# Tokenizer re-planned: query chain by halves, keys two pairs ahead, variance finished in PSUM

### Which function is being tuned?

```python
scale = c ** (-0.5)
x = features.reshape(b, c, h, s, w, s)
reduce_feats = x.mean((3, 5)).reshape(b, c, hw).transpose(0, 2, 1)
unf = x.transpose(0, 1, 2, 4, 3, 5).reshape(b, c, hw, n).transpose(0, 2, 3, 1)
q = _ln(reduce_feats, ln_q_w, ln_q_b) @ Wq.T          # one query a patch
kv = _ln(unf, ln_kv_w, ln_kv_b) @ Wkv.T               # a key and a value a pixel
attn = softmax(einsum('bhpd,bhpnd->bhpn', q * scale, k))   # 8 heads, over 16 pixels
aggre = einsum('bhpn,bhpnd->bhpd', attn, v)
return reduce_feats + aggre @ proj_w.T + proj_b
```

### What does the change do?

Everything is in the tokenizer. The query chain runs twice for each pair, on halves of 128 patches; its steps stand at other chunks, some of them in the next loop step. The query's weights are scaled by the layer norm's weight once at the start, which replaces `qa`, and the centred query is copied to SBUF (`qcs`). Keys are two pairs ahead in all eight chunks (before, seven chunks two ahead and one chunk one ahead). The squared mean is taken off the mean square by one more 128x512 matmul, which adds minus the identity times it to the PSUM bank; ScalarE then reads PSUM with its Relu. Adding the pooled base to the projected token is one more matmul with the identity, and ScalarE copies the token out instead of VectorE adding it. GpSimd's two row sums of the first half of the next pair move to chunks 6 and 7, each of its pixel sums moves behind by one chunk, and `first_rows`, `second_rows` and `columns` are the steps of its former pooling. The last two of the eight transfers that spread the softmax weights are issued behind the load of the second half of the pixels. The core of the diff:

```diff
     k.add("ident", eye)
+    k.add("minus", -eye)
...
-    PROJ = QUERY
+    PROJ = MEAN
...
                 if j == 0 and there(a):
-                    pool.wait_ge(x_in[sa][0], loads)
-                    pool.wait_ge(S["base"], past(a - 3))
-                    pool.wait_ge(S["qc"], past(a - 3))
-                    first_rows(a, sa, 0)
-                if j == 1 and there(a):
-                    pool_rest(a, sa, 0)
+                    columns(a, sa, 0)
                 if j == 2 and there(a):
-                    pool.wait_ge(x_in[sa][1], loads)
-                    first_rows(a, sa, 1)
+                    first_rows(a, sa, 1, loads)
...
                 if j == 4 and there(a):
-                    pool_rest(a, sa, 1)
-                if there(n):
-                    add_pixels(n, j)
+                    second_rows(a, 1)
+                    columns(a, sa, 1)
+                if j == 6 and there(a + 1):
+                    first_rows(a + 1, s, 0, 16 * (i + 2))
+                if j == 7 and there(a + 1):
+                    second_rows(a + 1, 0)
+                if j == 0:
+                    if there(n - 1):
+                        add_pixels(n - 1, NCH - 1)
+                elif there(n):
+                    add_pixels(n, j - 1)
...
+                    pe.wait_ge(S["tok"], a - 4)
...
             if h == 0:
-                pe.wait_ge(S["varq"], a)
+                pe.wait_ge(S["low0"], a)
...
                 last = mm(ps[32 * g:32 * g + 32, VAR, :], K("var_sel")[:, 32 * h:32 * h + 32], sq[:, g * CH:(g + 1) * CH],
-                          start=(h == 0), stop=(h == 1))
+                          start=(h == 0), stop=False)
...
+        def minus_square(a):
+            pe.wait_ge(S["mean2"], a + 1)
+            mm(ps[:, VAR, :], K("minus"), mean2[:, :], start=False, stop=True).then_inc(S["varq"], 1)
...
-        def project(n):
+        def query_centre(a, s, h):
+            pe.wait_ge(S["pooled"], 2 * a + h + 1)
+            pe.wait_ge(S["qr"], 2 * a + h)
+            at = s * TOK + h * HT
+            mm(ps[:, QUERY, h * HT:(h + 1) * HT], K("centre"), pooled[:, at:at + HT]).then_inc(S["qc"], 1)
+        def query_variance(a, h):
+            pe.wait_ge(S["qsq"], 2 * a + h + 1)
+            pe.wait_ge(S["qcs"], 2 * a + h + 1)
+            pe.wait_ge(S["qs"], 2 * a + h)
+            mm(ps[:, QUERY, TOK + h * HT:TOK + (h + 1) * HT], K("mean"), qsq[:, h * HT:(h + 1) * HT]).then_inc(S["qv"], 1)
+        def query_linear(a, h):
+            pe.wait_ge(S["qn"], 2 * a + h + 1)
+            pe.wait_ge(S["qcs"], 2 * a + h + 2 if not isinstance(a, int) else min(2 * a + h + 2, 2 * NP))
+            mm(ps[:, QUERY, TOK + h * HT:TOK + (h + 1) * HT], wqs[:, :], qn[:, h * HT:(h + 1) * HT]).then_inc(S["qq"], 1)
+        def project(n, s):
             pe.wait_ge(S["zred"], n * NCH + NCH)
-            pe.wait_ge(S["qs"], n + 4 if not isinstance(n, int) else min(n + 4, NP))
-            mm(ps[:, PROJ, 0:TOK], W("tok_wp"), z[:, :]).then_inc(S["pj"], 1)
+            pe.wait_ge(S["base"], n + 1)
+            pe.wait_ge(S["tok"], n)
+            pe.wait_ge(S["mean2"], n + 5 if not isinstance(n, int) else min(n + 5, NP))
+            p = s % 2
+            mm(ps[:, PROJ, 0:TOK], W("tok_wp"), z[:, p * TOK:(p + 1) * TOK], start=True, stop=False)
+            mm(ps[:, PROJ, 0:TOK], K("ident"), base[:, p * TOK:(p + 1) * TOK], start=False, stop=True).then_inc(S["pj"], 1)
...
-            m, ms, c = keyed(n, s, j)
+            m, ms = n + 2, (s + 2) % NX
...
                 keys_and_values(n, s, j)
-                if j == 0 and there(a):
+                if j == 0 and there(n + 1):
+                    score_mm(n + 1, 1)
+                if j == 1 and there(a):
+                    query_centre(a, sa, 0)
                     mean_mm(a, sa, 0, loads)
-                if j == SHIFT and there(n + 1):
-                    score_mm(n + 1, 1)
                 if j == 2:
-                    if there(n - 1):
-                        project(n - 1)
+                    if there(a - 1):
+                        query_linear(a - 1, 1)
...
                 if j == 3 and there(a):
+                    query_variance(a, 0)
+                if j == 4 and there(a):
...
                 if j == 5:
+                    if there(a):
+                        query_centre(a, sa, 1)
...
                         score_mm(n + 2, 0)
+                if j == 6:
                     if there(a):
-                        pe.wait_ge(S["pooled"], 2 * a + 2)
-                        pe.wait_ge(S["qs"], a)
-                        if there(n - 1):
-                            pe.wait_ge(S["tok"], n)
-                        mm(ps[:, QUERY, 0:TOK], K("centre"), pooled[:, sa * TOK:(sa + 1) * TOK]).then_inc(S["qc"], 1)
-                if j == 6 and there(a):
-                    pe.wait_ge(S["qsq"], a + 1)
-                    mm(ps[:, QUERY, TOK:2 * TOK], K("mean"), qsq[:, :]).then_inc(S["qv"], 1)
+                        query_linear(a, 0)
+                    if there(n - 1):
+                        project(n - 1, s - 1)
+                if j == 7 and there(a):
+                    query_variance(a, 1)
                     var_mm(a, 1)
-                if j == 7 and there(a):
-                    pe.wait_ge(S["qa"], a + 1)
-                    mm(ps[:, QUERY, TOK:2 * TOK], W("tok_wq"), qa[:, :]).then_inc(S["qq"], 1)
+                    minus_square(a)
...
             act.wait_ge(S["varq"], m + 1)
-            A(r, r, ACT.Relu).then_inc(S["low0"], 1)
+            act.wait_ge(S["er"], past(m - 1))
+            act.wait_ge(S["s1"], past(m - 1))
+            n = STRIDE * IMG
+            for k in range(CH // n):
+                at = (s % 2) * CH + k * n
+                v = rstd[:, at:at + n].rearrange("p (w i j) -> p w i j", i=STRIDE, w=SIDE, j=STRIDE)
+                last = A(v, by_patch(ps[:, VAR, :], k), ACT.Relu)
+            last.then_inc(S["low0"], 1)
...
+        def query_square(a, h):
+            act.wait_ge(S["qc"], 2 * a + h + 1)
+            act.wait_ge(S["qv"], past(2 * a + h - 1))
+            act.wait_ge(S["qn"], past(2 * a + h - 1))
+            A(qsq[:, h * HT:(h + 1) * HT], ps[:, QUERY, h * HT:(h + 1) * HT], ACT.Square, scale=1.0 / PX).then_inc(S["qsq"], 1)
+            A(qc[:, h * HT:(h + 1) * HT], ps[:, QUERY, h * HT:(h + 1) * HT], ACT.Copy).then_inc(S["qcs"], 1)
+        def query_rstd(a, h):
+            act.wait_ge(S["qv"], 2 * a + h + 1)
+            act.wait_ge(S["qq"], past(2 * a + h - 1))
+            A(qr[:, h * HT:(h + 1) * HT], ps[:, QUERY, TOK + h * HT:TOK + (h + 1) * HT], ACT.Abs_reciprocal_sqrt, bias=K("eps"))\
+                .then_inc(S["qr"], 1)
...
+        def query_out(a, s, h):
+            act.wait_ge(S["qq"], 2 * a + h + 1)
             act.wait_ge(S["kq"], past((a - 1) * NCH))
...
+            at = (s % 2) * TOK + h * HT
+            A(qs[:, at:at + HT], ps[:, QUERY, TOK + h * HT:TOK + (h + 1) * HT], ACT.Identity, bias=bq, scale=float(C) ** -0.5)\
+                .then_inc(S["qs"], 1)
+        def token(n, i, s):
+            act.wait_ge(S["pj"], n + 1)
+            A(H[:, bass.ds(i * (NX * TOK) + s * TOK, TOK)], ps[:, PROJ, 0:TOK], ACT.Copy).then_inc(S["tok"], 1)
...
             loads = 16 * (i + (s + AHEAD) // NX + 1)
+            if there(a - 1):
+                query_rstd(a - 1, 1)
+                rstd_of(a - 1, (sa - 1) % NX)
...
                 squares(a, sa, 0, loads)
-            if there(n):
-                base_of(n, s)
...
             if there(a):
+                query_square(a, 0)
+            if there(a - 1):
+                query_out(a - 1, (sa - 1) % NX, 1)
+            if there(a):
                 squares(a, sa, 1, loads)
+                query_rstd(a, 0)
                 mean_square(a)
-                query_square(a)
-                query_rstd(a)
-            if there(n + 2):
-                rstd_of(n + 2, (s + 2) % NX)
             if there(a):
-                query(a, sa)
+                query_square(a, 1)
+            if there(n):
+                base_of(n, s)
+            if there(n - 1):
+                token(n - 1, i, s - 1)
+            if there(a):
+                query_out(a, sa, 0)
...
+        V.tensor_scalar(wqs[:, :], W("tok_wq"), lnq16, None, ALU.mult).then_inc(S["prep_dve"], 1)
+        def query_norm(a, h):
+            dve.wait_ge(S["qr"], 2 * a + h + 1)
+            dve.wait_ge(S["qcs"], 2 * a + h + 1)
+            V.tensor_tensor(qn[:, h * HT:(h + 1) * HT], qc[:, h * HT:(h + 1) * HT], qr[:, h * HT:(h + 1) * HT], ALU.mult)\
+                .then_inc(S["qn"], 1)
...
-        def token(n, i, s):
-            dve.wait_ge(S["pj"], n + 1)
-            dve.wait_ge(S["base"], n + 1)
-            p = s % 2
-            V.tensor_tensor(H[:, bass.ds(i * (NX * TOK) + s * TOK, TOK)], ps[:, PROJ, 0:TOK], base[:, p * TOK:(p + 1) * TOK], ALU.add)\
-                .then_inc(S["tok"], 1)
...
-        def variance(a, s):
-            dve.wait_ge(S["var"], 2 * a + 2)
```

(196 more changed lines are left out.)

4 lines of the change are left out of this document (1 added, 3 removed).

### What did one profiled run look like?

How to read it: one execution, slowest core, us unless ns; L and a number is a source line. 1 busy time by engine, 2 the same in 40 slices (tenths; PEclk the granted TensorE clock), 3 DMA queues, 4 the chain that set the end, 5 groups by cost and what they waited for, 6 DMA issues and landing times. The chain is left out here.

```text
span 2486.7 us, 39176 instructions
## 1 busy us (share of the span) xinstructions
PE 2024.7 (81%) x12588; PEld 944.7 (38%) x12604; DVE 1736.4 (70%) x3816; ACT 1360.5 (55%) x2426; POOL 604.3 (24%) x631
## 2 busy tenths in 40 slices
PE   6777777877777788887777678777779999999997
PEld 2222222222223565655444445555522222223232
DVE  2777678777688555555799765675667877777776
ACT  4444444444443577776677656656535555555553
POOL 5666667767675000000000001101100000000000
PEclk9988899899899789989899979989779999999999
DMA  4656565666655100000000100000000000000000
GB/s 186 185 170 186 175 183 175 186 191 186 194 164 141 25 1 0 0 0 0 1 0 0 26 1 1 0 0 0 1 0 5 5 8 4 8 8 4 8 5 13
DMA packets 72599, 152.20 MB, mean 61 GB/s; under 512 B 25168, under 2 KB 27216, under 8 KB 64080
## 3 DMA queue, kind: packets, MB, share of 16 engines
q1 hardware_dynamic: 72528, 151.30, 20.5%
HBM read 138.69 MB, written 12.58 MB: 61 GB/s over the span
## 5 line engine op out<-in xcount | busy, mean ns | idle before, releaser
L1860 DVE SCALAR_TENSOR_TENSOR mo_hid<-psum,mo_nb,mo_gbs 128x1024 f32<-128x1024 f32 x256 | 328.2, 1282 | 138.9 <-ACT mo_gbs L1729 98.2
L1729 ACT ACTIVATE mo_gbs<-psum 128x1024 f32<-128x1024 f32 x256 | 261.0, 1020 | 226.7 <-PE psum L1632 226.7
L254 PE MATMUL psum<-tok_x,tok_wkc 64*64 64x256 f32 x2048 | 303.8, 421 | 19.5 <-DVE tok_zp L623 18.8
L609 DVE TENSOR_TENSOR tok_kq<-psum,tok_qs 128x512 f32<-128x512 f32 x256 | 175.7, 686 | 194.6 <-PE psum L254 194.2
L254 PE MATMUL psum<-tok_x,tok_wvc 64*64 64x256 f32 x2048 | 303.4, 421 | 5.6 <-DVE tok_zp L623 5.6
L1647 PE MATMUL psum<-mo_hid,mo_w2c 128*64 128x512 f32 x1024 | 276.6, 618 | 7.5 <-DVE mo_hid L1860 5.3
L1641 PE MATMUL psum<-mo_hs,mo_stage 64*128 64x512 f32 x1024 | 264.1, 594 | 0.3 <-DVE mo_dsel L1915 0.3
L1381 POOL TENSOR_TENSOR ho_mr<-ho_vps,ho_tab 128x256 f32<-128x256 f32 x32 | 23.2, 726 | 927.0 <-ACT ho_vps L1330 926.9
L364 POOL TENSOR_TENSOR tok_zh<-tok_zp 128x256 f32<-128x256 f32 x256 | 194.2, 760 | 222.4 <-DVE tok_zp L623 222.4
L254 PEld LDWEIGHTS psum<-tok_x,tok_wkc 64*64 64x64 f32 x2048 | 134.8, 143 | 242.5 <-issue 209.0
L623 DVE TENSOR_TENSOR tok_zp<-psum,tok_wide 128x512 f32<-128x512 f32 x256 | 174.1, 680 | 2.6 <-DMA tok_wide<-tok_shared 2.4
(11 more groups left out here) (295 smaller groups left out, 4284.6 us busy)
## 6 DMA issues: line engine op xcount, KB each, us to landing
tok_x<-x SPq DMA_DIRECT2D x64, 1024.0 KB, 5.2
tok_wide<-tok_shared SPq DMA_DIRECT2D x256, 256.0 KB, 4.8
tok_shared<-tok_share SPq DMA_DIRECT2D x32, 256.0 KB, 2.0
out<-mo_yb SPq DMA_DIRECT2D x64, 64.0 KB, 1.6
weights_sb<-weights_in SPq DMA_DIRECT2D x1, 1789.0 KB, 8.7
consts_sb<-consts SPq DMA_DIRECT2D x1, 1042.0 KB, 4.9
mo_stage<-experts_up SPq DMA_DIRECT2D x2, 512.0 KB, 6.4
mo_wdown<-experts_down SPq DMA_DIRECT2D x1, 512.0 KB, 8.9
```

What stands on the lines that cost most here:

```text
L254: return nc.tensor.matmul(out, lhsT, rhs, start=start, stop=stop, **kw)
L609: V.tensor_tensor(patches(kq[:, c * CH:(c + 1) * CH]), patches(ps[:, KEY[c % 2], :]), over_pixels(qs[:, at:at + CP], CP), ALU.mult).then_i ...
L1729: A(images(gbs[e % 2]), ps[:, GB:GB + 2, :], ACT.Copy).then_inc(S["gbs"], 1)
L1860: V.scalar_tensor_tensor(images(hid[e % 2]), ps[:, at:at + 2, :], nb1[:, e:e + 1], images(gbs[e % 2]), ALU.max, ALU.mult)\
```

### How long did it take before?

| | |
|---|---|
| time, median of 3 runs | 2478.46 us (2477.99 to 2493.49) |
| the profiled execution: its own time / its span | 2488.81 us / 2486.7 us |
| granted TensorE clock, mean | 0.919 of full speed |
| share of the span: TensorE, VectorE, ScalarE, GpSimd | 81%, 70%, 55%, 24% |
| tokenizer, from the start to the last token | about 822 us |

### What happened to the run time?

Run time went up by 3.2%.

The changed kernel took 2564.59 us (2560.95 to 2568.6, 4 runs), the kernel before, measured beside it, 2482.82 us: a ratio of 1.0324, 95% interval 1.0282 to 1.0365. It is 82 us slower.

A forecast was written before the change was run, and what follows sets the result against it. TensorE's fixed order, held up by the query chain, was taken to bound a pair: 25.7 - 5.1 + 1.7 = 22.3 us. Saving 3.4 us over 32 pairs, 109 us left nearly whole, gave 2372 us (range 2315 to 2440).

The forecast's parts named there:

- The step that failed: Query chain in the tokenizer: halves and later places give each handover several chunks, removing most of TensorE's 5.1 us wait.
- The slower case: ScalarE's fixed order holds TensorE at two half steps, about 2.5 us each: 27.3 us a pair, 2530 us; chance 0.07.
- TensorE's added work: Tokenizer: identity matmul about 0.6 us and minus-identity matmul about 1.1 us add about 1.7 us a pair on TensorE.
- The pair's time: Tokenizer before the change: 720 us divided by 28 query steps, giving 25.7 us a pair.
- The 5.1 us of waits: TensorE standing still at two places of the query chain before the change, 5.1 us a pair.
- the forecast gain of 3.4 us a pair: Tokenizer: 3.4 us saved on each of 32 pairs, 109 us, left nearly whole.
- the very figure predicted: Tokenizer pair after the change: 25.7 - 5.1 + 1.7 = 22.3 us, still above VectorE's floor near 18 us.

### Why was the prediction wrong?

It forecast 2372 us (2315 to 2440), 4.3% faster; the kernel took 2565 us, 3.2% slower.

**The main cause.** The new plan's own two waits are longer than those that it takes away, and TensorE has more work. In 15 pairs of the profiled run TensorE waits 4.7 us a pair at chunk 2 for ScalarE's copy of the next pair's first half, and 1.9 us at chunk 6 for VectorE's normalization: 6.6 us, where the kernel before waited 5.0 us at its two places. TensorE's busy time rose from 18.6 to 20.7 us a pair. Together a pair takes 27.3 instead of 24.2 us.

That the waits set the time is shown by two edits. With ScalarE's square and copy put ahead of its exponential, nothing else changed, the kernel took 2449 us instead of 2565, faster than the kernel before. With GpSimd's row sum put behind its pixel sum, nothing else changed, it took 2480 us: the wait for the normalization fell from 47 to 6 us between 100 and 820 us, and the one for the copy from 4.4 to 3.4 us a time. With both the kernel took 2432 us, 2% faster than before the change. The two gains overlap, since VectorE's held subtraction is a part of the wait for the copy.

**The step that failed** was "the halves and the later places of the chain's steps give each handover several chunks of other work, so most of the 5.1 us should go". It counted the chunks between a step and the one that feeds it. It left out the second wait of `query_linear`, which the diff shows: it also needs the copy of the half *after* its own; both lie in one PSUM bank. In program order that copy comes right behind the exponential, and the exponential behind work that VectorE does in the same chunk. So the handover had no chunk at all, and instead of most of 5.1 us going, 5.0 us became 6.6. The Trainium skill, "PSUM — Partial Sum Buffer", section "PSUM bank collisions raise a hardware error", says why such a wait is there: two engines may not access one bank in the same partitions at once, whether or not the bytes overlap. No run here shows that; the waits of this kernel obey it.

**The slower case was named, and given 7 in 100.** It was ScalarE's fixed order, "the one for the shifted scores ahead of the first half's squares", with two stalls of 2.5 us and 2530 us. That is the mechanism that the swap on ScalarE confirmed, for one of the two stalls; the other is VectorE's normalization, which it did not name. It was 35 us too mild: the stalls are 6.6 us together and not 5.0. Its 27.3 us a pair agrees with the measured one by luck, as it starts from 25.7 us and not from 24.2.

**The normalization** got no term. With both operands in SBUF it takes 1357 instead of 415 ns, with half the elements, because VectorE holds it until GpSimd's row sum is over: with the row sum moved it is 310 ns. VectorE's multiplications with an operand in PSUM kept their 0.68 us beside the same row sums. The kernel before shows the hold in the subtraction of the scores (about 2.0 us beside a row sum, 0.68 without one), so it could have been read there:

```profile
L645 DVE TENSOR_TENSOR tok_score<-tok_score,tok_top 128x512 f32<-128x512 f32 x29 | 38.4, 1323 | 0.0
```

**TensorE's added work** was put at 1.7 us a pair on the path. The two matmuls measured 1.1 and 0.6 us, so the term was right in size. What it costs hangs on the slack around it: the variance part, the larger of the two, cost 18 us when added to the kernel before, 40 to 46 us inside the changed kernel (2519 us with it taken out and seven tiny matmuls put ahead of the loop) and nothing clear of the scatter once the waits were gone. The token's part and the new plan of the keys were never taken out alone.

**The pair's time** was mis-counted. 720 us were divided by the 28 recorded query steps, which gives 25.7 us; but the last three steps of the tokenizer have no query, and VectorE's sum of the softmax, once a step, occurs 30 times in the stretch. The starts of ScalarE's square of the mean give 24.2 us. The 5.1 us of waits were right, since both waits occur 28 times (5.0 us in the 15 pairs), so the forecast gain of 3.4 us a pair does not hang on this error.

**The clock** gave some more away. After the long wait TensorE's granted clock is at its lower level, 1.2 instead of 2.4 GHz, for some microseconds (0.63 of full speed as a mean from 431.4 to 435.4 us, 0.99 in the 18.5 us that follow): from 433.47 to 435.4 us the 64x256 matmuls take 0.64 instead of 0.38 us, and the mean squares, half of which stand behind the wait, average 819 ns, 641 before. Before the change it could happen as well, behind the wait at the end of the step (0.50 from 436 to 439 us, after 2.7 us of waiting). With the two orders swapped the same matmuls took 1.2 us a pair less than in the changed kernel, at a mean clock of 0.96 instead of 0.90.

**Why the kernel with both orders swapped is not at 2372 us either.** A pair takes 22.3 us there, the very figure predicted, but by luck: it comes from a true 24.2 us and not 25.7, so the gain is 1.9 us a pair and not 3.4. TensorE's idle time fell from 5.5 to 2.8 us a pair, and its busy time rose from 18.6 to 19.5 us. The last square of the mean starts 53 us earlier than before the change, and the kernel is 53 us shorter than the kernel before, measured beside it. What is left of the waits is, in 720 us, 48 us for the pooled pixels, 21 us for the normalization and 16 us for ScalarE's copy of the finished query. GpSimd itself waits 71 us for its loads (12.5 us before the change); whether that is what holds up the pooled pixels was not tested.

### What carries over to other kernels?

In a plan where each engine has a fixed order, check every wait of a moved step, the ones that only keep a buffer free too, and follow each to the instruction that stands in front of its releaser; the distance in chunks to the producer says nothing about that one. A copy from PSUM to SBUF can make VectorE's reader slower, if it then has two SBUF operands and GpSimd works beside it (1357 ns here, 310 with GpSimd's row sum elsewhere). And gains of two edits need not add up: 116 us with one order swapped and 84 us with the other gave 132 us together, since the two waits share a part. Run both together before adding them up.

### What did the runs show of the hardware?

**VectorE behind GpSimd.** A VectorE instruction with two SBUF operands that starts during a GpSimd instruction reading SBUF ends only after it: 2.10 instead of 0.28 us for 128x128, 2.24 instead of 0.68 us for 128x512. The first ends 0.15 us behind the row sum's end and the second 0.55 us, in every pair where they meet. The same holds behind GpSimd's shorter additions: the normalization took 0.41 to 0.87 us there and ended 0.15 us behind them. The multiplications with an operand in PSUM and the reduction (one operand) kept their 0.68 and 0.41 us. The Trainium skill, "SBUF — State Buffer", section "Who interferes with whom", says just this of two SBUF inputs against a GpSimd instruction that reads SBUF; these traces agree.

**A loop's place in the instruction stream.** Taking one matmul a pair out of TensorE's loop made TensorE fetch instructions again: 85 instruction packets instead of 40 and idle spells of 2 to 7 us on issue, in groups one loop turn (four pairs) apart. Seven tiny matmuls ahead of the loop brought the packets back to 40 and the time from 2540 to 2519 us, and from 2479 to 2427 us in the kernel with ScalarE's and GpSimd's orders swapped as well. The Trainium skill, "Runtime: NRT & Kernel Launch", section "Instruction fetch mechanics", speaks of blocks of 16 KiB and of a stall when a branch leaves the window; the 45 packets more carry 0.73 MB, 16 KB each, which agrees. The waits on issue are 36 and 30 us of the stretch from 100 to 820 us, and the gains 21 and 52 us, so the gain is not the waits alone. Which places are bad was not looked for.
